# A Mamba and SwiGLU layer on one core: other PSUM banks and another engine for the first softplus, and another order around the last norm

### What does this kernel compute?

```python
# x: (4, 2048, 256); D_INNER = 512, N_STATE = 16, DT_RANK = 16, K_CONV = 4
x_in, res = jnp.split(x @ W_in, 2, axis=-1)
x_conv = silu(_causal_dw_conv(x_in, conv_w, conv_b))
dt, Bm, Cm = jnp.split(x_conv @ W_x, [DT_RANK, DT_RANK + N_STATE], axis=-1)
delta = jax.nn.softplus(dt @ W_dt + b_dt)
A = -jnp.exp(A_log)
# scan over time: h = exp(delta*A)*h + delta*B*u ; y = sum_n h*C + u*D
y = _selective_scan(x_conv, delta, A, Bm, Cm, D)
attn = y * silu(res) @ W_out
x = _layernorm(x + attn)
gate = x @ (w_gate / 127).T; up = x @ (w_up / 127).T        # HIDDEN = 768
x = _layernorm(x + (silu(gate) * up) @ (w_down / 127).T)
```

### Which lines change?

Chunk 0: the list of banks for the front part begins with the two banks of y, so that the dt products of blocks 2 and 3 go to these, and those of B, C and dt and of block 0 to the two spare banks. The dt product of block 1 is issued before the two broadcasts of B. The positive part of delta is no longer a pass of its own in chunk 0 (VectorE for blocks 0 and 1, ScalarE for 2 and 3): one VectorE instruction takes max(x, 0) from PSUM and adds the logarithm. TensorE waits only for two of the banks before it begins on chunk 1.

End: ScalarE does all of the last weighings before the norm of chunk 14, and TensorE computes u times D of the tail's two tiles of y before the last turn of the weighed states, not behind it.

```diff
--- before.py
+++ after.py
@@ -275,7 +275,8 @@
 
         def front_bank(c, name):
             if isinstance(c, int) and c == 0:
-                return (fill_banks + [ht_upper, ht_lower] + y_upper)[FIRST_AT[name] % FIRST_BANKS]
+
+                return (y_upper + fill_banks + [ht_upper, ht_lower])[FIRST_AT[name] % FIRST_BANKS]
             return fill_bank(name)
 
         def front_filled(c, name):
@@ -293,12 +294,11 @@
 
         def times_u(eng, unit, c, par, m):
 
-            if isinstance(c, int) and c == 0:
-                eng.wait_ge(conv_raw, FIRST_CONVS.index(m) + 1)
-            elif m == 0:
+            if m == 0:
                 eng.wait_ge(u_ready, c)
             d = delta[:, par, m, :]
-            eng.wait_ge(relu_ready, c * DB + m + 1)
+
+            eng.wait_ge(relu_ready, (c - 1) * DB + m + 1)
             eng.wait_ge(softplus_step, (c * DB + m + 1) * 3)
             unit.tensor_tensor(d, d, du[:, par, m, :], ALU.add).then_inc(delta_ready, 1)
             eng.wait_ge(delta_ready, c * DB + m + 1)
@@ -506,6 +506,9 @@
                         return
                     if isinstance(i, int) and not 0 <= i + later < NCH or not front and seen:
                         continue
+                    if front and i + later == 0:
+
+                        return
                     s, per, count = taken[FILLS[n]]
                     pe.wait_ge(s, i * per + (later * per + count))
                     if front or not back_by:
@@ -764,15 +767,16 @@
             dt_b(0, 0, 2)
             dt_b(0, 0, 3)
             dt_proj(0, "dt0", 0)
+            dt_proj(0, "dt1", 1)
             for n in range(PIECE):
                 first_b(n)
-            dt_proj(0, "dt1", 1)
             turn_c(0)
             for m in range(2, DB):
                 dt_proj(0, f"dt{m}", m)
-            for name in FIRST_FILLS[-FIRST_BANKS:]:
-                s, _, count = taken[name]
-                pe.wait_ge(s, count)
+
+
+            pe.wait_ge(xd_ready, 2)
+            pe.wait_ge(delta_ready, 1)
             pe.wait_ge(res_loaded, 16)
             for beat in range(NH):
                 fill_ahead(-1, beat)
@@ -789,14 +793,22 @@
                         fill_ahead(i, beat)
 
             steps(step)
-            for beat in range(NH):
-                turns(NCH, NCH % 2, beat, False, True)
-
-            def tail_turn_y(name, k):
+            def tail_skip(name, k):
 
                 for m in range(DB):
                     nc.tensor.matmul(tail_bank(name)[:, tile(m)], diag_d[:, m, :], u[:, LPAR, m, tile(UPPER + k)],
                                      start=(m == 0), stop=False, skip_group_check=True)
+
+            for beat in range(NH):
+                if state_due(BACK_AT[1], NCH, beat) == (LAST, NS - 1):
+
+                    pe.wait_ge(h_ready, NCH * NH)
+                    for k in range(LOWER):
+                        tail_skip(f"y{UPPER + k}", k)
+                turns(NCH, NCH % 2, beat, False, True)
+
+            def tail_turn_y(name, k):
+
                 pe.wait_ge(acc_done, NCH * NSUM - (LOWER - 1 - k))
                 for m in range(DB):
                     mm = turn_onto(tail_bank(name)[:, tile(m)], acc[:, LPAR, k, tile(m)], m == DB - 1)
@@ -909,7 +921,8 @@
 
                         d = delta[:, par, m, :]
                         done = (c * DB + m) * 3
-                        if not (isinstance(c, int) and c == 0 and m < PIECE):
+
+                        if c:
                             nc.scalar.activation(du[:, par, m, :], b[:, :], ACT.Relu).then_inc(relu_ready, 1)
                         nc.scalar.activation(d, b[:, :], ACT.Abs).then_inc(softplus_step, 1)
                         act.wait_ge(softplus_step, done + 1)
@@ -1402,26 +1417,29 @@
             for n in range(PIECE):
                 nc.vector.tensor_copy(row_of_b(n), ident[:, XB + n:XB + n + 1].broadcast_to([P, P])).then_inc(rows_set, 1)
 
-            def first_relu(m):
-                name = f"dt{m}"
-
-                dve.wait_ge(softplus_step, 3 * m + 1)
-                nc.vector.tensor_scalar(du[:, 0, m, :], front_bank(0, name)[:, :], 0.0, None, ALU.max)\
-                    .then_inc(relu_ready, 1)
+            def first_u(m):
+
+                d = delta[:, 0, m, :]
+                dve.wait_ge(softplus_step, 3 * (m + 1))
+                nc.vector.scalar_tensor_tensor(out=d, in0=front_bank(0, f"dt{m}")[:, :], scalar=0.0, in1=d,
+                                               op0=ALU.max, op1=ALU.add).then_inc(delta_ready, 1)
+                dve.wait_ge(delta_ready, m + 1)
+                dve.wait_ge(conv_raw, FIRST_CONVS.index(m) + 1)
+                nc.vector.tensor_tensor(du[:, 0, m, :], d, u[:, 0, m, :], ALU.mult).then_inc(du_ready, 1)
 
             dve.wait_ge(a_exp, 1)
             nc.vector.tensor_scalar(a_s[:, :, :], a_s[:, :, :], -1.0, None, ALU.mult).then_inc(a_ready, 1)
             for n in range(PIECE):
                 dve.wait_ge(first_b_ready, n + 1)
                 nc.vector.tensor_copy(brep[:, 0, n, :], da[n][:, :]).then_inc(b_loaded[0], 8)
-                first_relu(n)
-            times_u(dve, nc.vector, 0, 0, 0)
+                if n == 0:
+                    first_u(0)
 
             def step(i, par):
                 first = isinstance(i, int) and i == 0
                 for beat in range(NH):
                     if first and beat + 1 < DB:
-                        times_u(dve, nc.vector, 0, 0, beat + 1)
+                        first_u(beat + 1)
                     scan(i, beat)
                     sums(i, par, beat, first, False)
                     if not first:
```

### What did one profiled run look like?

The page is one execution under the profiler, slowest core; times in us unless marked ns, Lnnn a source line. Parts: engine busy times, 40 slices in busy tenths (PEclk is TensorE's granted clock), DMA queues, the critical chain, the costliest instruction groups (busy, mean ns, idle before and its releaser), DMA issues.

```text
span 1877.0 us, 32488 instructions
## 1 busy us (share of the span) xinstructions
PE 1722.7 (92%) x10128; PEld 1294.4 (69%) x10128; DVE 1706.9 (91%) x1960; ACT 1642.0 (87%) x2774; POOL 1646.2 (88%) x1620
## 2 busy tenths in 40 slices
PE   7879899998989999898998989999898998988788
PEld 3546676776767677676776767677676776767677
DVE  4988999999999999999999999999999999999994
ACT  4897998989899898998989899898998989898774
POOL 3889799898999989899898999989899898989970
PEclk9999999999999999999999999999999999999899
DMA  7313114041231313214141231313214141221100
GB/s 234 113 46 118 64 57 146 35 147 50 87 113 67 126 47 128 76 57 146 36 146 58 90 112 59 124 46 133 71 57 146 35 148 56 101 92 35 57 23 24
DMA packets 82107, 164.56 MB, mean 88 GB/s; under 512 B 10369, under 2 KB 28033, under 8 KB 81938
## 3 DMA queue, kind: packets, MB, share of 16 engines
q1 hardware_dynamic: 80498, 160.90, 25.0%
q10 hardware_dynamic: 1440, 1.58, 0.3%
HBM read 87.47 MB, written 8.91 MB: 51 GB/s over the span
## 4 chain that ended last, share of the span: by engine, by line
PE 66%; ACT 22%; POOL 5%; issue 5%; DVE 2%; DMA 0%; DVEq 0%; SPq 0%; ACTq 0%; POOLq 0%
PE fill L519 11%; PE ht_upper L694 9%; PE ht_lower L694 9%; PE y_upper L719 8%; PE fill L634 8%; PE fill L603 5%; PE fill L624 5%; ACT da L1036 4%; POOL dbu L1178 4%; ACT gt L1045 3%; PE fill L534 3%; ACT L1135 2%; ACT L1124 2%; PE fill L573 2%; ACT kb L932 2%
## 5 line engine op out<-in xcount | busy, mean ns | idle before, releaser
L1178 POOL TENSOR_TENSOR dbu<-du,brep 128x512 f32<-128x512 f32 x1024 | 1313.2, 1310 | 167.6 <-DVE h L1338 142.6
L1338 DVE TENSOR_TENSOR_SCAN h<-da,carry,dbu 128x512 f32<-128x512 f32 x960 | 1188.4, 1271 | 98.4 <-ACT da L1036 94.9
L1036 ACT ACTIVATE da<-delta,a_s 128x512 f32<-128x512 f32 x960 | 655.5, 689 | 90.2 <-DVE h L1338 83.8
L1045 ACT ACTIVATE gt<-ht_upper,ct 128x512 f32<-128x512 f32 x512 | 348.8, 681 | 64.0 <-PE ht_upper L694 57.2
L694 PE MATMUL ht_upper<-ident,h 128*128 128x128 f32 x2048 | 319.4, 280 | 67.7 <-DVE h L1338 55.9
L694 PEld LDWEIGHTS ht_upper<-ident,h 128*128 128x128 f32 x2048 | 247.6, 143 | 184.8 <-DVE h L1338 100.1
L1350 DVE SCALAR_TENSOR_TENSOR acc<-ht_lower,ct,acc 128x512 f32<-128x512 f32 x480 | 349.3, 728 | 24.2 <-PE ht_lower L694 24.2
L694 PE MATMUL ht_lower<-ident,h 128*128 128x128 f32 x2048 | 318.6, 279 | 38.3 <-DVE acc L1350 34.0
L719 PE MATMUL y_upper<-ident,gt 128*128 128x128 f32 x2048 | 317.8, 279 | 1.8 <-ACT gt L1045 1.8
L694 PEld LDWEIGHTS ht_lower<-ident,h 128*128 128x128 f32 x2048 | 245.8, 144 | 100.8 <-issue 48.9
L719 PEld LDWEIGHTS y_upper<-ident,gt 128*128 128x128 f32 x2048 | 246.9, 144 | 74.7 <-ACT gt L1045 39.9
(11 more groups left out here) (193 smaller groups left out, 1878.5 us busy)
## 6 DMA issues: line engine op xcount, KB each, us to landing
brep<-b_rows SPq DMA_DIRECT2D x127, 512.0 KB, 3.7
xs<-xin SPq DMA_DIRECT2D x242, 256.0 KB, 2.5
xr<-x SPq DMA_DIRECT2D x16, 512.0 KB, 4.3
xt_s<-x_t SPq DMA_DIRECT2D x15, 512.0 KB, 5.1
out<-xr SPq DMA_DIRECT2D x15, 512.0 KB, 3.9
win_s<-w_in SPq DMA_DIRECT2D x2, 512.0 KB, 5.1
h<-xin SPq DMA_DIRECT2D x4, 256.0 KB, 3.8
h<-xin ACTq DMA_DIRECT2D x4, 256.0 KB, 4.5
```

Of the source, the lines that this page charges most:

```text
L1036: nc.scalar.activation(dst[:, :], delta[:, par, m, :], ACT.Exp, scale=a_s[:, m, n:n + 1])\
L1045: nc.scalar.activation(gt[:, (n * UPPER + k) % GT, :], ht_upper[:, :], ACT.Copy, scale=ct[:, par, k, n:n + 1])\
L1178: nc.gpsimd.tensor_tensor(dbu[:, beat % DBU, :], du[:, par, m, :], brep[:, n // PIECE % 2, n % PIECE, :], ALU.mult).then_inc(dbu_ready, 1)
L1338: nc.vector.tensor_tensor_scan(h[:, n % 2, m, 0:T], da[beat % 2][:, :] if slot is None else da_ahead[:, slot, :], dbu[:, beat % DBU, :], c ...
```

### How long did it take before?

| | |
|---|---|
| time, median of 3 runs | 1875.53 us (1874.55 to 1875.8) |
| profiled execution | 1878.86 us, span 1877.0 us |
| mean granted TensorE clock | 0.972 |
| PE busy | 1722.7 us (92%) |
| VectorE busy | 1706.9 us (91%) |
| GpSimd busy | 1646.2 us (88%) |
| ScalarE busy | 1642.0 us (87%) |
| TensorE in the chain that ended last | 66% |

### Faster or slower?

Change in run time: -0.23%.

The changed kernel took 1871.86 us (median of 14 runs, 1869.37 to 1874.97), the kernel before 1875.45 us beside it. The ratio is 0.9977, 95% interval 0.9970 to 0.9984: faster by 0.23%, or 4.3 us (3.0 to 5.6); the two medians themselves lie 3.6 us apart. Its profiled execution took 1872.09 us, with a span of 1870.3 us.

A forecast was written before the change was run, and what follows sets the result against it. The prediction took waits through ScalarE and TensorE's half-clock first projections of chunk 1 to bound the start, and the last weighing behind norm work the end. About 2.7 + 1.4 = 4.1 us gave 1871.5 us, range 1869.6 to 1874.0.

The forecast's parts named there:

- the first scan: Start of chunk 0: walking the chain anew, the first scan was to start near 34.1 instead of 34.83 us.
- the early begin: TensorE, chunk 1: new banks let projections begin behind the dt matmuls, near 32 us instead of 37.08, at clock 1.00.
- bound at its start: From 25 to 50 us: waits run through ScalarE, then TensorE's half-clock first projections of chunk 1; scan 5 begins at 46.40.
- The size at the start: Chunk 0: scan 5 was to begin at 43.3 to 43.75 us, a gain of 2.6 to 3.1 us.
- a VectorE pass less for each of the four blocks: Start of chunk 0: VectorE was to lose a pass of 0.68 us for each of four blocks.
- the head start lasts: Chunk 0 behind scan 5: nothing there waits for an absolute time, so the 2.6 to 3.1 us should last.
- u times D leaving its place behind the last turn: Tail, TensorE: of 1.78 us saved behind the last turn, about 1.4 was to be kept at the first output projection.
- The other side: Slow clock, later wait in chunk 0, last turn and tail's first residual each delayed 1 us: 1876.5 us; slower 0.03.

### Why was the prediction right, and which of its steps were not?

**The main cause.** The change gains at two separate places. At the start of chunk 0, the shorter softplus (for each of the blocks 0 and 1 one VectorE pass less, for blocks 2 and 3 no Relu on ScalarE), with the dt product of block 1 put ahead of the broadcasts of B, starts the first scan 1.10 us earlier and scan 4 1.8 us earlier. No run separates these two; with the new banks and the early begin alone the first scan moved by nothing (-0.01 us). TensorE's first three projections of chunk 1 no longer hold ScalarE up, which gives another 1.9 us at scan 5. With only the start changed, the kernel was faster by 0.23% (0.14 to 0.32), about 4.3 us. At the end, the last weighing comes before 2.9 us of norm work, which moves the first output projection of the tail by 1.66 us; with only the end changed, it was faster by 0.11% (0.03 to 0.20), about 2.1 us. The two places sum to 3.6 + 1.7 = 5.3 us in the traces; the whole change measured 4.3 us (3.0 to 5.6), no more than the start alone (2.6 to 6.0). That the end adds its 1.7 us on top of the start is read from the traces and from the kernel with only the end changed; the difference of those two times does not show it.

**Where the kernel was bound at its start: right.** The forecast said that scan 5 waits for an exp on ScalarE, which waits for a copy of the third projection, which comes late because TensorE begins the three projections late and works at half speed. It did: with 40 useless transposes in the kernel before, which filled 4.4 us of TensorE's 4.9 us wait, the granted clock stayed at 1.00 (2.4 GHz), the twelve records of these projections took 5.39 us instead of 8.09, and scan 5 began 2.32 us earlier although they started no sooner. That is against the one profile of the kernel before, whose clock was low for 5.4 us of these projections; against two others of the same start code it is 1.65 and 1.34 us.

**What removes it: the forecast credited one half, and the other does it too.** The forecast put the gain on the early begin that the new banks allow. With the early begin alone, scan 5 was 2.34 us earlier, and the time changed by 0.06%, which its interval (0.9985 to 1.0003) does not tell from nothing. With that begin held back and the shorter softplus kept, scan 5 was 3.68 us earlier, as with the whole change (3.70), and the kernel took 1870.36 us. So in these profiles the early begin adds nothing at scan 5 once the softplus is short: counted from the first write of B's rows, the Abs of the last block, for which TensorE waits, then ends 1.1 us sooner, and TensorE begins 1.35 us sooner (9.51 instead of 10.86 us). But in the profile with the begin held back the clock was full as well, which by the transposes is itself worth 2.32 us at scan 5. At the clock of the kernel before (8.09 us for the twelve records) the third projection, and scan 5 behind it, would come only those 1.35 us sooner; that is an estimate, and no profile shows this case. The times do not settle it: 1.35 us at the start and 1.7 at the end are 3.0 us, and the gain measured for that kernel has the interval 2.8 to 6.9 us. What the early begin does give at scan 5 is independence from the clock of the third projection. In the changed kernel's profile the third projection ran mostly at half speed and took 3.00 us, in that of the start alone 1.96 us at a clock of 1.00, and scan 5 gained 3.70 and 3.67 us.

**The size at the start: too small at the first scan.** Forecast 2.6 to 3.1 us at scan 5, measured 3.70 against the one profile of the kernel before. Two kernels with the same start code, those with only the end and only the norm changed, had scan 5 0.67 and 0.98 us sooner than that profile, with a clock that fell for a shorter part of the projections; against them the gain is 3.0 and 2.7 us, within the forecast. The first scans came at the same time in all three, so there the miss is one of the forecast: the chain was walked with the old durations, and the step that was mis-sized is the first scan, forecast a gain of 0.7 us, measured 1.10. By scan 3 the gain was 1.8 us: scan 3 had waited 0.74 us for its exp, which stood behind the copy of the first projection, and now waited 0.25 us. Scan 5 then followed scan 4 at once (42.51 behind 41.28 us) and no longer waited for the third projection. The forecast also counted a VectorE pass less for each of the four blocks; it is only blocks 0 and 1, since for 2 and 3 the fused pass takes the place of the old addition. GpSimd's first product took 1.27 us instead of 1.59, and VectorE's second, which overlaps it, 1.36 instead of 1.64; the same VectorE product took 0.69 us with no GpSimd instruction beside it. The lines, first of the kernel before, then of the changed one:

```profile
32.55 0.68 DVE L303 TENSOR_TENSOR delta<-delta,du 128x512 f32<-128x512 f32 x1
...
32.77 1.59 POOL L1178 TENSOR_TENSOR dbu<-du,brep 128x512 f32<-128x512 f32 x1 [20.50 <-DVE du L305]
...
33.27 1.64 DVE L305 TENSOR_TENSOR du<-delta,u 128x512 f32<-128x512 f32 x1
```

```profile
31.53 0.68 DVE L1424 SCALAR_TENSOR_TENSOR delta<-ht_upper,delta 128x512 f32<-128x512 f32 x1
...
31.79 1.27 POOL L1193 TENSOR_TENSOR dbu<-du,brep 128x512 f32<-128x512 f32 x1 [19.45 <-DVE brep L1434]
```

Before, GpSimd's began at 32.77 while VectorE added two SBUF operands (32.55 to 33.23); now the fused pass stands there. This agrees with the Trainium skill, "SBUF — State Buffer", sections "SBUF: two separate sides" and "Who interferes with whom", which says that a VectorE instruction with two SBUF inputs and a GpSimd instruction that reads SBUF take turns on one shared pair of ports, each for a whole instruction, and that a VectorE instruction with at most one SBUF input (outside the modes that use both ports) does not contend: the fused pass, with one input in PSUM, took 0.68 us at 31.53, beside GpSimd's product from 31.79 on.

**That the head start lasts: right in general, not in every profile.** The kernel with only the start changed kept it through chunk 0 (3.93 us at scan 6, 3.92 at scan 24). The changed kernel's profile lost 1.2 us by scan 24, and three others lost 1.0 to 1.2 us there: TensorE waited 1.13 us ahead of the third convolution of chunk 1, whose input came late: the last packet landed 5.7 us behind the issue, and 4.1 us in the kernel before. The times, from the first write of B's rows:

```
                     transfers issued   16 KB of instructions fetched   convolution starts   later by
kernel before                   38.87               38.24 to 39.57                43.92       5.05
only the end changed            38.19               43.71 to 44.73                43.24       5.05
only the start changed          34.95               41.11 to 42.08                40.00       5.05
whole change                    35.28               38.16 to 39.24                41.53       6.25
early begin held back           34.93               36.14 to 37.45                41.02       6.09
early begin alone               37.00               39.90 to 40.94                43.25       6.25
only the norm changed           37.88               40.75 to 41.68                43.98       6.10
TensorE kept busy               36.29               30.40 to 31.33                41.35       5.06
```

In the four late ones a fetch of instructions falls 1.2 to 2.9 us behind the issue of the transfers, whose first packet moves 1.2 us behind it; in the others the fetch is over before that packet or begins behind the convolution's start. That the fetch is the cause is argued from this coincidence; no run was made for it. The loss does not belong to the change: three of these kernels have the same code up to the tail (before, only the end, only the norm), their fetches fell at 38.24, 43.71 and 40.75 us, and only the last was late.

**The end: the right sum, credited to one half alone.** The forecast was 1.4 us, said to come from u times D leaving its place behind the last turn, and it took ScalarE's new order for worth nothing. As forecast, the last turn of the changed kernel stayed where it was against TensorE's work before it, and the first output projection gained 1.66 us. But with ScalarE's order alone and u times D left where it was, it gained 1.91 us. TensorE has the same 3.1 us of work ahead of that projection either way (1.78 for u times D, 1.32 for three turns), and what can be saved is its idle wait of 1.75 us. ScalarE's order takes this wait away by itself. Moving the products fills it; by itself that should gain about as much, since 1.78 us of work fits a wait of 1.75, but this is an estimate, and no run was made of it. Once ScalarE's order is changed the products need not move, and moving them costs 0.25 us, since the last turn then comes behind them, VectorE multiplies y later, and TensorE waits 0.28 us for that product.

**The other side did not come.** The forecast had named what could make the kernel slower: half clock through the third projection with a later wait that takes back the head start, a last turn that is delayed by 1 us, and a first residual of the tail that waits for the norm. The clock did fall in the third projection, and the later wait of 1.13 us came, but 2.39 us of the start's gain was left at scan 24. The last turn was not delayed against the kernel before, and the tail's first residual did not wait for the norm: the one step of that norm for which it waits, a product of 0.20 us on GpSimd, began at 1833.35, and the residual came at 1835.86, behind TensorE.

### What carries over to other kernels?

When an idle wait of TensorE ends in a burst of work, look at the granted clock of the burst as well: here 1.3 to 2.3 us of the chain, by profile, was half clock and not waiting, and transposes put into the gap removed it. When two changes act on one wait, their gains do not add, and each alone may take the wait away: at the end the order of the norm alone gave 1.91 us and both together 1.66, and at scan 5 the early begin alone gave 2.34 us, all but that begin 3.68, and everything 3.70. So take each back by itself, and run each by itself, before crediting either. Gains at the two ends of a span can be read to 0.1 us from traces where the clock was the same, but 15 chunks between them drifted by up to 3.9 us from profile to profile with the same code, so a gain of 0.2% needs the timed runs.

### What did the runs show of the hardware?

The granted clock of TensorE in the same code is not the same from one execution to the next. In the kernel before it was 0.50 from 35.7 to 42.5 us, over about seven of the twelve records of the first three projections (8.09 us for the twelve); in the kernel with only its end changed, whose start is the same code, these windows gave:

```profile
32.00:35.50 3.50, 0.73 (x2) 0.00 (x0) 3.43 (x5) 3.43 (x8) 1.58 (x1) 0.91 0.87 280
35.50:38.90 3.40, 1.29 (x2) 0.81 (x3) 3.37 (x4) 3.34 (x8) 2.04 (x2) 0.50 0.31 109
38.90:42.30 3.40, 3.40 (x6) 1.26 (x6) 2.93 (x4) 1.15 (x3) 2.05 (x3) 0.59 0.00 0
```

There the twelve records took 7.40 us, and scan 5 came 0.67 us earlier; with only the norm changed, again the same start code, they took 7.08 us, and scan 5 came 0.98 us earlier. TensorE's idle wait before them was 4.9 us in all three, and the clock fell 3.5, 2.1 and 4.9 us behind its start. Shorter waits went either way. With the begin held back, TensorE sat idle for 3.5 us and the clock did not fall; with the early begin alone it sat idle for 3.6 us and the clock fell 1.3 us after it had resumed; with the whole change it fell 0.8 us after TensorE had resumed from 2.5 us of idle time, and with the start alone, after the same wait, not at all. The Trainium skill, "TensorE: Matmul & The Clock Gate", section "What's actually happening", says of the clock's rise at the start of a kernel that the activity windows are free-running and that the point of transition therefore varies from run to run; the traces show the same of its fall. Over a whole profile the half clock was granted for 106.1 us in the kernel before and for 87.2 to 104.7 us in the others, in 20 to 22 stretches.
